# Text rows finished inside the fusion turns, expert tables computed before the expert stage, down weights loaded in two halves

### What does this kernel compute?

```python
img = patchify(x) @ W.T + b;  img = concat([cls, img]) + pos_emb      # (64, 197, 192)
for _ in range(2):                                                    # text: (64, 77, 192), 12 heads
    t = batchnorm(h + softmax_attention(h), g1, b1)                   # statistics over batch and position
    h = batchnorm(t + (t @ Wf + bf), g2, b2)
x = concat([img, h], axis=1)                                          # (64, 274, 192)
y = layernorm(x)
x = x + causal_linear_attention(y) @ Wo * sigmoid(y @ Wg)             # 4 heads of 64, q, k = elu + 1
y = layernorm(x)
n = y * rsqrt(mean(y**2) + 1e-6) * ln_w
p = softmax(n @ w_router);  expert = argmax(p)                        # 16 experts, at most 64 rows each per batch
z = relu(n @ wi[expert]) @ wo[expert]        (n itself where the expert is full)
out = x + y + max(p) * z
```

### What was edited?

1. The last loop of the text stage is gone. The text stays column-wise (`h`) and goes with its scale and shift (`txt_aff`) into the fusion stage. Each fusion turn that starts a batch maps that batch's 77 columns on ScalarE, turns them on TensorE into bank `B[1]`, and ScalarE copies them into `h`. The bank is also that of the turned normed rows and of the turned attention output, so TensorE waits for `text_ready` ahead of them.
2. The tables of experts and offsets are computed at the end of the fusion stage, after VectorE's last turn: counts and running ends on 16 partitions with one matmul against a triangle, the comparison as [16 x 153], and the two sums over experts as two matmuls with one output row.
3. `wo` is split in two. The lower half of every expert is loaded in 16 pieces during fusion turns 16 to 46; SyncE's loop is written out for that. The upper half is loaded after the first six loads of the table in the expert stage, and TensorE waits for it just before tile 0's down product, not ahead of everything.

```diff
 # text stage: ScalarE, TensorE, VectorE lose the last loop
-            with act.Fori(0, FSTEPS // 2) as j:
-                for par in range(2):
-                    q = 2 * j + par
-                    act.wait_ge(y_stored, 4 * q + 4)
-                    act.activation(tb[:, par, 0, :], h[:, 0, ds(q * FCOL, FCOL)], ACT.Identity,
-                                   scale=aff2[:, 0, 0:1], bias=aff2[:, 1, 0:1])
-                    act.activation(tb[0:D1, par, 1, :], h[0:D1, 1, ds(q * FCOL, FCOL)], ACT.Identity,
-                                   scale=aff2[0:D1, 0, 1:2], bias=aff2[0:D1, 1, 1:2]).then_inc(y_ready, 1)
-                        pe.transpose(ps_s[0:TXT, k % 2, 0:D0], tb[:, par, 0, t], ident[:])
-                        pe.transpose(ps_s[0:TXT, k % 2, D0:D], tb[0:D1, par, 1, t], ident[0:D1, 0:D1]).then_inc(y_turned, 1)
-                    dve.tensor_copy(txt[:, ds(b, 1), :], ps_s[0:TXT, par, 0:D]).then_inc(y_stored, 1)
+            dve.wait_ge(aff2_ready, LAYERS + 1)
 # fusion stage, SyncE
+            for b in range(BATCH + LAG):
                 if b >= LAG:
                     store_rows(b - LAG, (b - LAG) % 2)
+                if b < BATCH:
+                    load_image(b, b % 2)
+                if b % 2 == 0 and 16 <= b < 16 + 2 * EXP:
+                    e = b // 2 - 8
+                    sp.dma_start(wo_low[:, e, :, :], io["wo"][:, e, 0:FC // 2, :]).then_inc(wo_in, 16)
 # fusion stage, ScalarE, one turn
                 if a:
-                    if not isinstance(i, int) or i >= 4:
-                        act.wait_ge(l_ready, i - 3)
-                        act.wait_ge(base_ready, i - 3)
-                    act.activation(h[0:TXT, p4, 2, :], txt[:, ds(i, 1), :].rearrange("p b n -> p (b n)"), ACT.Copy).then_inc(text_ready, 1)
+                    if i >= 1:
+                        act.wait_ge(tx_turned, i)
+                    act.activation(tx[:, 0, :], txt[:, 0, i * TXT:(i + 1) * TXT], ACT.Identity, scale=txt_aff[:, 0, 0:1], bias=txt_aff[:, 1, 0:1])
+                    act.activation(tx[0:D1, 1, :], txt[0:D1, 1, i * TXT:(i + 1) * TXT], ACT.Identity,
+                                   scale=txt_aff[0:D1, 0, 1:2], bias=txt_aff[0:D1, 1, 1:2]).then_inc(tx_made, 1)
                 if b1:
...
                         act.activation(r_sb[:, n, :], B[3 + n][:, 0:SEQ], ACT.Relu).then_inc(qk_read, 1)
+                if a:
+                    act.wait_ge(tx_turned, i + 1)
+                    if i >= 4:
+                        act.wait_ge(l_ready, i - 3)
+                        act.wait_ge(base_ready, i - 3)
+                    act.activation(h[0:TXT, p4, 2, :], B[1][0:TXT, 0:D], ACT.Copy).then_inc(text_ready, 1)
 # fusion stage, TensorE, one turn
                 if d:
                     counts(i - 4)
+                if a:
+                    pe.wait_ge(tx_made, i + 1)
+                    pe.transpose(B[1][0:TXT, 0:D0], tx[:, 0, :], ident[:])
+                    pe.transpose(B[1][0:TXT, D0:D], tx[0:D1, 1, :], ident[0:D1, 0:D1]).then_inc(tx_turned, 1)
...
                 if c:
                     pe.wait_ge(normed, i - 2)
+                    if a:
+                        pe.wait_ge(text_ready, i + 1)
                     turned(rt[:, q2, :, :], B[1], B[2]).then_inc(nT_turned, 1)
 # fusion stage, after the turns: TensorE, VectorE
+            pe.wait_ge(nt_ready, 1)
+            pe.matmul(B[0][0:EXP, 0:1], mask[0:EXP, 0:EXP], one_nt[:, 1:2], start=True, stop=True).then_inc(ends_done, 1)
+            pe.wait_ge(past_ready, 1)
+            pe.matmul(B[1][0:1, 0:TILES], one_nt[:, 0:1], past[:], start=True, stop=True)
+            pe.matmul(B[2][0:1, 0:TILES], one_nt[:, 1:2], past[:], start=True, stop=True).then_inc(tiles_done, 1)
+            ch.step(dve.tensor_tensor(cnt_diag[:], cnt[:], ident[0:EXP, 0:EXP], ALU.mult))
+            ch.step(dve.tensor_reduce(out=cnt_p[:], in_=cnt_diag[:], axis=AX.X, op=ALU.add))
...
+            dve.tensor_scalar(past[:], tnum[:], ends[:, 0:1], None, ALU.is_ge).then_inc(past_ready, 1)
...
+            ch.step(dve.tensor_scalar(offs_i[:], offs[:], float(EXP * REGION), None, ALU.min))
 # expert stage
-            sp.dma_start(wo[:], io["wo"]).then_inc(loaded, 16)
-            sp.wait_ge(tiles_ready, 1)
             for p in range(AHEAD + 1):
                 load_ids(p, p, None)
+            sp.dma_start(wo_high[:], io["wo"][:, :, FC // 2:FC, :]).then_inc(loaded, 16)
...
-            pe.wait_ge(loaded, 16)
-            pe.wait_ge(tiles_ready, 1)
...
+                if isinstance(t, int) and t == 0:
+                    pe.wait_ge(loaded, 16)
                 for f in range(FC):
+                    wo = (wo_low, wo_high)[f // HC]
+                    mm = pe.matmul(ps_y[:, 0:D], hidT[:, par, f, :], wo[:, ds(e, 1), f % HC, :].rearrange("p e n -> p (e n)"),
                                    start=(f == 0), stop=(f == FC - 1))
...
-            ch.step(dve.tensor_tensor(past[:], tnum[:].unsqueeze(2).to_broadcast(w), ends[:].unsqueeze(1).to_broadcast(w), ALU.is_ge))
-            ch.step(dve.tensor_reduce(out=expert[:], in_=past[:], axis=AX.X, op=ALU.add))
-            ch.step(dve.tensor_tensor(past[:], past[:], nt[:].unsqueeze(1).to_broadcast(w), ALU.mult))
-            ch.step(dve.tensor_reduce(out=start[:], in_=past[:], axis=AX.X, op=ALU.add))
...
-            dve.sem_inc(tiles_ready, 1)
```

More of the change, by code:

```diff
@@ L96, in sem, with text_phase @@
         return self.ctx.enter_context(self.nc.semaphore(f"{self.prefix}_{name}"))
-def text_phase(nc, io, txt, ident, image_dram, sems):
+def text_phase(nc, io, h, aff2, ident, image_dram, sems):
     with ExitStack() as ctx:
@@ L103, in text_phase @@
         S.sem = lambda name: sems.sem(f"t_{name}")
-        h = S.sb("h", [128, 2, BATCH * TXT])
         ids = S.sb("ids", [TXT, BATCH], I32)
@@ L136, in text_phase @@
         aff1 = S.sb("aff1", [128, 2, 2])
-        aff2 = S.sb("aff2", [128, 2, 2])
         tb = S.sb("tb", [128, 2, 2, FCOL])
@@ L165, in text_phase @@
         t_ready, f_ready, u_made, u_ready = S.sem("t_ready"), S.sem("f_ready"), S.sem("u_made"), S.sem("u_ready")
-        y_ready, y_turned, y_stored = S.sem("y_ready"), S.sem("y_turned"), S.sem("y_stored")
         dve_chain, passed_dve, passed_pool = S.sem("dve_chain"), S.sem("passed_dve"), S.sem("passed_pool")
@@ L363, in _ @@
                                        scale=aff1[0:D1, 0, 1:2], bias=aff1[0:D1, 1, 1:2]).then_inc(t_ready, 1)
-            act.wait_ge(aff2_ready, LAYERS + 1)
-            with act.Fori(0, FSTEPS // 2) as j:
-                for par in range(2):
-                    q = 2 * j + par
-                    act.wait_ge(y_stored, 4 * q + 4)
-                    act.activation(tb[:, par, 0, :], h[:, 0, ds(q * FCOL, FCOL)], ACT.Identity,
-                                   scale=aff2[:, 0, 0:1], bias=aff2[:, 1, 0:1])
-                    act.activation(tb[0:D1, par, 1, :], h[0:D1, 1, ds(q * FCOL, FCOL)], ACT.Identity,
-                                   scale=aff2[0:D1, 0, 1:2], bias=aff2[0:D1, 1, 1:2]).then_inc(y_ready, 1)
             for q in range(2):
@@ L529, in _ @@
             dve.sem_inc(u_made, 2)
-            dve.sem_inc(y_stored, 8)
             dve.wait_ge(loaded, 16 * LOADS)
@@ L620, in _, with fusion_phase @@
                 affine(aff2, FSTEPS, 3, 2 * layer + 2, aff2_ready)
[L621 to L624, removed]
-                    dve.tensor_copy(txt[:, ds(b, 1), :], ps_s[0:TXT, par, 0:D]).then_inc(y_stored, 1)
+            dve.wait_ge(aff2_ready, LAYERS + 1)
 def carry(engine, sem):
     engine.sem_inc(sem, 1)
-def fusion_phase(nc, io, out, txt, ident, image_dram, rows_dram, table_dram, run, sems):
+def fusion_phase(nc, io, out, txt, txt_aff, ident, image_dram, rows_dram, table_dram, run, wo_low, expert_i, offs_i, sems):
     with ExitStack() as ctx:
@@ L639, in fusion_phase @@
         image = S.sb("image", [CH, 2, 2, D])
+        tx = S.sb("tx", [128, 2, TXT])
         posb = S.sb("pos_bias", [CH, 2, D])
@@ L653, in fusion_phase @@
         minus_half = S.sb("minus_half", [CH, NC_])
+        tnum = S.sb("tnum", [EXP, TILES])
+        rows0 = S.sb("rows0", [1, TILES])
+        cnt, cnt_diag = S.sb("cnt", [EXP, EXP]), S.sb("cnt_diag", [EXP, EXP])
+        cnt_p, cnt_i, nt_i = S.sb("cnt_p", [EXP, 1]), S.sb("cnt_i", [EXP, 1], I32), S.sb("nt_i", [EXP, 1], I32)
+        one_nt, ends = S.sb("one_nt", [EXP, 2]), S.sb("ends", [EXP, 1])
+        past, start, offs = S.sb("past", [EXP, TILES]), S.sb("start", [1, TILES]), S.sb("offs", [1, TILES])
         pad_ids = S.sb("pad_ids", [128, TABLE // 128], I32)
@@ L703, in fusion_phase @@
         kt_turned, kt_ready, st_done, st_ready = S.sem("kt_turned"), S.sem("kt_ready"), S.sem("st_done"), S.sem("st_ready")
+        tx_made, tx_turned = S.sem("tx_made"), S.sem("tx_turned")
+        nt_ready, ends_done, past_ready, tiles_done = S.sem("nt_ready"), S.sem("ends_done"), S.sem("past_ready"), S.sem("tiles_done")
+        wo_in = S.sem("wo_in")
         rows_out = [S.sem("rows_out0"), S.sem("rows_out1")]
```

(87 more changed lines are left out.)

### What did one profiled run look like?

The page is one execution under the profiler, slowest core; times in us unless marked ns, Lnnn a source line. Parts: engine busy times, 40 slices in busy tenths (PEclk is TensorE's granted clock), DMA queues, the critical chain, the costliest instruction groups (busy, mean ns, idle before and its releaser), DMA issues. The chain is left out here.

```text
span 3013.1 us, 84969 instructions
## 1 busy us (share of the span) xinstructions
PE 2732.9 (91%) x31030; PEld 2324.9 (77%) x31031; DVE 1729.8 (57%) x4832; ACT 1052.8 (35%) x2759; POOL 1393.5 (46%) x2080
## 2 busy tenths in 40 slices
PE   8998887888796999999999999999929999999998
PEld 8997775677544777777777877777728988889888
DVE  2107886687652777777777777777742322223222
ACT  1115554555432444444444444444301111111111
POOL 4403432234302566666666666666634444444443
PEclk9999999999876999999999999999959999999999
DMA  7870000000001111111111111111145655555553
GB/s 228 263 217 1 0 0 1 2 0 0 1 0 37 33 44 43 43 44 43 41 37 43 43 44 43 43 44 44 37 161 181 197 174 175 176 182 194 177 174 107
DMA packets 148144, 249.84 MB, mean 83 GB/s; under 512 B 47151, under 2 KB 111662, under 8 KB 147624
## 3 DMA queue, kind: packets, MB, share of 16 engines
q1 hardware_dynamic: 86168, 101.61, 11.5%
q10 hardware_dynamic: 35360, 99.89, 10.5%
q0 software_dynamic: 26352, 44.60, 4.3%
HBM read 185.05 MB, written 65.69 MB: 83 GB/s over the span
## 5 line engine op out<-in xcount | busy, mean ns | idle before, releaser
L1345 POOL DMA_INDIRECT out<-m_ob,m_ids x153 | 158.4, 1036 | 384.2 <-DVE m_ob L1521 379.5
L1444 PE MATMUL m_y<-m_wo,m_hidT 128*128 x1836 | 324.0, 327 | 0.7 <-DVE m_ob L1521 0.7
L1444 PEld LDWEIGHTS m_y<-m_wo,m_hidT 128*128 128x128 f32 x1836 | 294.9, 191 | 1.1 <-issue 1.0
L1427 PE MATMUL m_u<-m_xa,m_wi 128*128 128x128 f32 x1836 | 239.4, 282 | 32.4 <-issue 30.9
L1509 DVE TENSOR_SCALAR m_hidT<-m_u 128x384 f32<-128x384 f32 x153 | 85.4, 558 | 318.9 <-PE m_u L1433 318.9
L1427 PEld LDWEIGHTS m_u<-m_xa,m_wi 128*128 128x128 f32 x1836 | 232.9, 198 | 34.7 <-issue 34.7
L1379 ACT ACTIVATE m_hidT<-m_u 128x384 f32<-128x384 f32 x153 | 75.0, 490 | 515.5 <-PE m_u L1433 515.5
L829 POOL DMA_INDIRECT expert_table<-f_tid_i,f_slot x192 | 193.5, 1008 | 58.6 <-issue 53.4
L838 POOL TENSOR_SCALAR f_ob<-f_rt 99x192 f32<-99x192 f32 x192 | 155.2, 818 | 92.0 <-DVE f_rt L1235 91.9
L977 PE MATMUL f_quad<-f_wv,f_xT 128*99 128x256 f32 (+1 forms) x768 | 196.8, 391 | 0.0
L560 DVE TENSOR_REDUCE t_top<-t_scores 77x12 f32<-77x924 f32 x128 | 138.8, 1085 | 95.0 <-PE t_scores L432 95.0
(11 more groups left out here) (246 smaller groups left out, 6822.7 us busy)
## 6 DMA issues: line engine op xcount, KB each, us to landing
m_wi<-in_wi ACTq DMA_DIRECT2D x153, 576.0 KB
t_patches<-in_patches SPq DMA_DIRECT2D x49, 768.0 KB, 5.4
token_rows<-f_rt SPq DMA_DIRECT2D x64, 150.0 KB
token_rows<-f_rt SPq DMA_DIRECT2D x64, 148.5 KB
image_rows<-t_image ACTq DMA_DIRECT2D x49, 192.0 KB, 5.5
f_image<-image_rows SPq DMA_DIRECT2D x128, 73.5 KB
m_wo<-in_wo SPq DMA_DIRECT2D x1, 9216.0 KB, 25.8
token_rows<-f_rt SPq DMA_DIRECT2D x64, 116.7 KB
```

Source lines behind the costliest of these rows:

```text
L1345: pool.indirect_dma_start(out=out.rearrange("b t n -> (b t) n"), out_offset=bass.IndirectOffsetOnAxis(ap=idt[:, p:p + 1], axis=0), in_=ob[ ...
L1427: pe.matmul(ps_u[f // HC][:, c * TILE:(c + 1) * TILE], wi[:, w, f * 128:(f + 1) * 128], xa[:], start=(c == 0), stop=False, skip_group_chec ...
L1444: mm = pe.matmul(ps_y[:, 0:D], hidT[:, par, f, :], wo[:, ds(e, 1), f, :].rearrange("p e n -> p (e n)"), start=(f == 0), stop=(f == FC - 1))
```

### How fast was the old version?

| | |
|---|---|
| median of three runs | 3015.7 us |
| the profiled execution's own time | 3015.01 us |
| its span, first to last instruction | 3013.1 us |
| mean granted TensorE clock | 0.956 of full |

### What happened to the run time?

Faster: a run takes 3.3% less time than it did.

The changed kernel takes 2916.4 us (median of four runs, 2915.47 to 2916.54) against 3015.6 us (the kernel before, median of its four runs): ratio 0.967, interval 0.9653 to 0.9687.

A forecast was written before the change was run, and what follows sets the result against it. The prediction took TensorE to bound the fusion and expert stages. It summed 48 us (text loop) plus 22 (expert start) less 25 (turns and ramp) to 45 us gained: 2970 us, range 2955 to 2990.

The forecast's parts named there:

- The text stage's last loop: End of the text stage: the last loop runs alone from 865.0 to about 912.5 us; removing it gives about 48 us.
- the first turn's ramp: Start of the fusion stage: the first turn's longer ramp costs 1 us.
- The turns: Fusion stage, 64 turns: two added turnings and two waits cost 0.25 to 0.55 us a turn, 0.37 middle, 24 us.
- TensorE idles only 0.47 us in a turn: Fusion turn: TensorE bounds the stage, so work added to its turns costs in full.
- The expert stage's start: Expert stage up to the first down product: it comes near 2252 instead of 2274.09, 22 us gained.
- The tables hid behind the end of the fusion stage: End of the fusion stage: the new table work hides behind GpSimd's last scatters.
- the forecast 2240: Expert stage's start: with tables ready, ids and rows should be there near 2240.
- the load of the upper half of `wo`: Expert stage's start: about 13 us, half of 25.8, issued near 2239 and sharing the engines with `wi`.

### Why was the prediction right in direction and missed in size?

The change was forecast to take 45 us away (2970 us, range 2955 to 2990) and took 99 (3015.6 to 2916.4 us). The main cause of the miss lies outside what the change does: in the kernel before, TensorE stood still at each of six back jumps of its loop in the expert stage, 42.6 us in all, and in the changed kernel it doesn't. The sum had held the expert stage's time behind its first down product to be the same. With these stalls taken out of the kernel before by nothing but idle instructions (semaphore increments that nothing waits for) it took 2972.0 us, and from there the change takes 55.6 us. In that remainder errors of the sum partly cancel, which is luck: it was some 24 us too dear on the turns and some 13 us too hopeful elsewhere. In four parts:

- **The text stage's last loop: right.** Taking it out was priced at 48 us, less 1 for the first turn's ramp; up to the first turned row of the fusion stage 44.6 us came. The loop's work is gone as forecast. But 5.0 us now pass between the text stage's last VectorE operation (to 863.55 us) and the first of the fusion stage (868.53), where they were 0.3 us (913.03 to 913.31). What fills them was not tested.

```profile
868.53 0.53 POOL L761 MEMSET f_pad_ids<- 128x513 int32 x1 [5.56 <-POOLq L101]
```

- **The turns: wrong, 24 us too dear.** Two turnings of text were added to each of the 64 turns of the fusion stage and priced at 0.37 us a turn; over the whole stage 0.4 us were gained and none lost. The step that failed was that TensorE idles only 0.47 us in a turn, so that work added to its turns costs in full. The turn takes 19.37 us in both traces. In the middle of its 24 key-query products TensorE waits for ScalarE's last reading of the key projections: before, that reading ends at 2142.93 us and the matmul behind it starts at 2142.98; after, 2097.93 and 2097.99. A grouped row of 24 matmuls swallows that wait, and the busy share counts it as work. The two turnings put the products off by 0.18 us (from 0.21 to 0.39 us behind the start of the last counting matmuls, L1028 and L1018), and the products then take 1.47 us instead of 1.65; the states (L951, L941) come 1.79 us behind those counting matmuls both times. Before:

```profile
2141.86 0.29 PE L1028 MATMUL f_bank<-f_hot,f_ones 99*99 99x16 bf16 x3
2142.07 1.65 PE L926 MATMUL f_quad<-f_qk 64*99 64x99 f32 x24
2143.65 0.92 PE L951 MATMUL f_bank<-f_va,f_kt 99*64 99x65 f32 x24
```

After:

```profile
2096.87 0.29 PE L1018 MATMUL f_bank<-f_hot,f_ones 99*99 99x16 bf16 x3
2097.01 0.31 PE L1031 MATMUL f_bank<-g_ident,f_tx 128*77 128x128 f32 x1
2097.25 0.28 PE L1032 MATMUL f_bank<-g_ident,f_tx 64*77 64x64 f32 x1
2097.26 1.47 PE L916 MATMUL f_quad<-f_qk 64*99 64x99 f32 x24
2098.66 0.92 PE L941 MATMUL f_bank<-f_va,f_kt 99*64 99x65 f32 x24
```

  With the turnings done twice the turn grew by 0.33 us and the kernel by 20 us. So the room was real, and one pair nearly filled it.

- **The expert stage's start: 14.2 us, not 22.** The tables hid behind the end of the fusion stage as forecast: they were done at 2176.7 us, and the expert stage opened at 2186.2, 45 us earlier than before like all that precedes it. The first gathered rows were turned at 2195.86 us, near the forecast 2240 once these 45 us are taken off. The term that was mis-sized is the load of the upper half of `wo`, taken as half of 25.8 us. It took 21.59 us, 8.6 more than the 13 in the sum, with the loads of `wi` and the gathers beside it, and the first down product waited 9.4 us for it. The wait cost another 3 us behind it, at the half clock.

- **The loop of the expert stage: 39.4 us that no term had.** This is the step that decided the miss: without it the gain would have been some 56 us and the time near 2960 us, inside the stated range. Before, TensorE stood 5.0 to 5.4 us at each of the six back jumps of its loop of 18 tiles, ran some 1.4 us longer at the half clock behind each, and fetched its instructions anew in every pass; that makes 42.6 us, of which the changed kernel gives 3 back behind its wait for `wo`. The changed kernel's loop has the same 1615 instructions in number, and neither stalls nor fetches there. In the kernel before the code's place decides, not its work: 100 idle instructions put ahead of the loop took 43 us off it (3015.2 to 2972.0 us), 30 did the same (2971.7 us), and 256 left it as it was (3016.6 us). In the changed kernel 199 brought six shorter stalls back (2938.8 us), while 100, 229 and 248 brought none. So of the 99 us, about 43 were to be had without the change, and what the change does by its own work is some 56 us. That the changed kernel escapes the stalls by its place alone is argued and not shown: no place was found at which it stands 5 us, and that the long stalls also need the unsplit `wo` was not tested.

The Trainium skill, "Runtime: NRT & Kernel Launch", section "Instruction fetch mechanics", says that TensorE's instruction memory holds 2048 instructions and is refilled in blocks of 256, and that a taken branch to a block outside the current window of two must wait until that block has been fetched. The traces agree in kind: the fetches are of 16 KB (41 packets, 0.67 MB), some nine of them go with each pass, and TensorE stands still at the back jumps. They don't agree with a window of two blocks: the loop of 1615 instructions made its jumps in the changed kernel without one fetch. As an estimate from that page's 2048 and 256, the body lies in seven blocks or in all eight by its place within a block. The runs on the kernel before show that this place matters: counted in the built programs, a loop that starts at 203 within its group of 256 stalled, also one whole group further on, and one at 233 or 47 did not. In the changed kernel 173 stalled, and 74, 203, 222 and 230 did not. These counts don't fit the estimate as they stand: 203 and 233 both give eight blocks, and 203 stalled in one kernel and was clear in the other. A shift between the count and the true place, slightly different in the two kernels, would reconcile them, and no run tests it. Why the stalls at 173 were shorter is open too.

Was the stall to be seen beforehand? Yes: among the groups of the page before the change stands the line below, whose last numbers are the idle time ahead of it and what ended most of it, and the prediction passed over it. That the change would remove that idle time was not to be read from it.

```profile
L1427 PE MATMUL m_u<-m_xa,m_wi 128*128 128x128 f32 x1836 | 239.4, 282 | 32.4 <-issue 30.9
```

### What carries over to other kernels?

Before a change to a kernel with long written-out loops is priced, look for waits on "issue" at the back jumps and for instruction fetches within the loop: they can come or go with any instruction added ahead of them. A test is cheap, the same kernel with some idle instructions ahead of the loop, in two or three counts (30 and 100 cleared this one, 256 did not), and it keeps an accident of place from being booked as the gain of a change. And a TensorE that reads 97% busy, as in these turns, may still have room in the middle of a grouped row: compare the length of the turn with what ends its inner waits before added work is priced in full.

### What did the runs show of the hardware?

- TensorE's loop of 1615 instructions ran through its passes with no instruction fetch in one place (no fetch from 2380 to 2860 us), and with 41 fetches of 16 KB in 420 us and a stall of some 5 us per pass in another.
- After 5.35 us of standing still the granted clock was 0.50 for 2.7 us (twelve matmuls in 2.90 us); after five shorter stalls of 1.79 to 2.39 us it did not fall so (the same twelve in 1.58 us, granted 1.00 behind the first), but after the sixth, of 2.12 us, it did (2.68 us, granted 0.55). After the 9.4 us wait for `wo` the first twelve down products took 4.20 us, later ones 1.95.
- 248 semaphore increments that nothing waits for, at the head of the fusion stage, held TensorE until 906.5 us; 129 held it until 888.4 us; without any it took up its first text rows at 882.7 us. Estimated from the difference of the two, 18.1 us for 119 increments, that is about 0.15 us each.
